# Layer 0 of a graph network: where ACT waits for its own count copy, and from which tick gathered blocks are summed

**Profiler page.** The page is one execution under the profiler, slowest core; times in us unless marked ns, Lnnn a source line. Parts: engine busy times, 40 slices in busy tenths (PEclk is TensorE's granted clock), DMA queues, the critical chain, the costliest instruction groups (busy, mean ns, idle before and its releaser), DMA issues.

```text
span 2453.7 us, 46383 instructions
## 1 busy us (share of the span) xinstructions
PE 2183.7 (89%) x14802; PEld 1337.3 (55%) x14802; DVE 1176.3 (48%) x3931; ACT 678.3 (28%) x1218; POOL 1693.6 (69%) x1735
## 2 busy tenths in 40 slices
PE   1589999999789999999999967999999999999998
PEld 0224444444344444445555545777777777777676
DVE  8867777777521111242333244444444444444443
ACT  4766666666420000020011033111111111111111
POOL 4467777777167777467777727777777777777775
PEclk9869999999999999999999987899999989998988
DMA  4278888988579989678888744444444444444442
GB/s 119 105 243 287 286 278 282 292 283 287 174 240 265 272 267 272 195 217 258 271 255 263 232 124 143 114 114 118 115 112 119 118 116 114 116 120 112 119 114 55
DMA packets 329388, 465.42 MB, mean 190 GB/s; under 512 B 36484, under 2 KB 278055, under 8 KB 322487
## 3 DMA queue, kind: packets, MB, share of 16 engines
q1 hardware_dynamic: 255656, 263.83, 36.9%
q0 software_dynamic: 66288, 135.86, 19.4%
q10 hardware_dynamic: 7200, 62.72, 6.5%
HBM read 378.63 MB, written 83.64 MB: 188 GB/s over the span
## 4 chain that ended last, share of the span: by engine, by line
PE 44%; POOL 23%; issue 12%; ACT 10%; DVE 6%; ACTq 2%; DMA 1%; DVEq 1%; POOLq 0%
PE bank L1039 28%; POOL gath L767 22%; ACT shared L847 9%; PE bank L1086 4%; PE bank L1014 2%; PE bank L1063 2%; PE bank L995 2%; PE bank L998 2%; ACTq L847 1%; DVE region L1519 1%; DMA gath<-table,src_sb 1%; PE bank L1244 1%; PE bank L1245 1%; DVE region L1593 1%; PE bank L1101 1%
## 5 line engine op out<-in xcount | busy, mean ns | idle before, releaser
L767 POOL DMA_INDIRECT gath<-table,src_sb x1641 | 1600.6, 975 | 576.8 <-issue 526.8
L1039 PE MATMUL bank<-region,parts 128*128 128x500 f16 (+2 forms) x4116 | 952.8, 369 | 8.9 <-DVE dense_sum L1485 8.8
L1039 PEld LDWEIGHTS bank<-region,parts 128*128 128x128 bf16 x4116 | 359.9, 97 | 373.1 <-issue 21.2
L847 ACT CAST shared<-bank 128x490 f32 x600 | 373.4, 622 | 187.0 <-ACT shared L847 139.8
L1477 DVE TENSOR_TENSOR acc<-acc,bank 128x31 f32 (+1 forms) x564 | 108.6, 193 | 508.6 <-PE bank L998 365.3
L1086 PE MATMUL bank<-shared,parts 128*128 128x384 bf16 x1890 | 349.9, 335 | 0.0
L1593 DVE TENSOR_TENSOR region<-bank,gath 128x384 f32<-128x384 f32 x260 | 144.6, 556 | 413.4 <-issue 207.5
L942 ACT ACTIVATE region<-region 128x384 f32<-128x384 f32 x260 | 135.8, 522 | 741.2 <-DVE region L1593 729.7
L995 PE MATMUL bank<-onehot,region 128*128 128x31 f32 x1662 | 235.7, 280 | 84.6 <-DVE onehot L1467 46.7
L995 PEld LDWEIGHTS bank<-onehot,region 128*128 128x128 f32 x1662 | 238.9, 208 | 123.2 <-ACT region L942 103.4
L1014 PE MATMUL bank<-region 128*128 128x490 bf16 x600 | 231.8, 397 | 49.0 <-ACT shared L847 30.0
(11 more groups left out here) (165 smaller groups left out, 1362.4 us busy)
## 6 DMA issues: line engine op xcount, KB each, us to landing
region<-counts SPq DMA_DIRECT2D x234, 625.0 KB
counts<-shared ACTq DMA_DIRECT2D x50, 1225.0 KB
region<-in_edge_T SPq DMA_DIRECT2D x138, 384.0 KB, 3.4
gath<-table,src_sb POOLq DMA_INDIRECT x1641
region<-counts SPq DMA_DIRECT2D x35, 500.0 KB
table<-parts SPq DMA_DIRECT2D x36, 384.0 KB, 2.6
shared<-in_src_row SPq DMA_DIRECT2D x17, 192.0 KB, 3.7
acc<-in_x SPq DMA_DIRECT2D x12, 256.0 KB, 5.3
```

The costliest lines, as they stand in the source:

```text
L767: pool.indirect_dma_start(out=(gath if l == 3 else gath_parts)[:, BT * place + j, :], out_offset=None, in_=table[l], in_offset=bass.Indire ...
L847: nc.scalar.copy(stage[:, g % 2, :, bass.ds(at, CW)], count_bank(t)).then_inc(counts_ready, 1)
L1039: mm = nc.tensor.matmul(sum_bank(ordinal)[:, 0:g * G].rearrange("p (b n) -> p b n", b=g), parts[:, hi, a, :], ring[:, q, 0:g, h * G:(h + 1 ...
```

**Timings so far.**

| | before |
|---|---|
| time, median of 3 runs | 2455.05 us |
| time of the profiled execution | 2455.64 us |
| its span | 2453.7 us |
| TensorE matmuls (PE), busy | 2183.7 us (89%) |
| VectorE (DVE), busy | 1176.3 us (48%) |
| ScalarE (ACT), busy | 678.3 us (28%) |
| GpSimd (POOL), busy | 1693.6 us (69%) |
| first and last count copy (L847) start | 72.8 and 650.1 us |
| first and last gather of layer 0 (L767) start | 118.9 and 618.1 us |

**Reference program.**

```python
def _sage_conv(x, src, dst, W_l, b_l, W_r):
    msg_sum = jax.ops.segment_sum(x[src], dst, num_segments=N)
    deg = jax.ops.segment_sum(jnp.ones((src.shape[0],), x.dtype), dst, num_segments=N)
    agg = msg_sum / jnp.maximum(deg, 1.0)[:, None]
    return agg @ W_l.T + b_l + x @ W_r.T
h1 = jax.nn.relu(_sage_conv(x, src, dst, W_l1, b_l1, W_r1))
h2 = jax.nn.relu(_sage_conv(h1, src, dst, W_l2, b_l2, W_r2))
h2 = h2 + h1
out = _sage_conv(h2, src, dst, W_l3, b_l3, W_r3)
...
# the second layer: messages = silu([nodes[src], edge_features] @ mw1 + mb1),
# summed by dst, then an update of the nodes
```

**Change tried.** Two things. In ACT's loop the value that gives the place of the next copy is worked out and held in a register (`snap`) right after the copy before it, and the wait for that copy, which was an instruction of its own ahead of the copy, is now carried by the copy itself. Reading the places of the next group moves behind the copy as well. And the sums of gathered blocks begin at tick 56 in place of 78, at the same distance: the last one moves from tick 593 to 571.

```diff
-BLOCK_FROM, BLOCK_NUM, BLOCK_DEN, BLOCK_TAIL = 78, 40, 9, 4
+BLOCK_FROM, BLOCK_NUM, BLOCK_DEN, BLOCK_TAIL = 56, 40, 9, 4
...
+                    def place_of(t):
+                        return act.snap(((three[t % GT // BT] >> (7 * (t % BT))) & (P - 1)).with_bounds(min_val=0, max_val=G - CW))
+
                     three = [places(k) for k in range(GT // BT)]
                     coming = []
+                    at = place_of(0)
                     for t in range(NC):
                         g = t // GT
-                        if t > 0 and t % GT == 0:
-                            three, coming = coming, []
-                        if t % GT in PLACES_AT and g + 1 < NG:
-                            coming.append(places((g + 1) * GT // BT + len(coming)))
-                        at = ((three[t % GT // BT] >> (7 * (t % BT))) & (P - 1)).with_bounds(min_val=0, max_val=G - CW)
                         if t % GT == 0:
                             after(act, counts_out[g % 2], 16 * (g // 2))
                         act.wait_ge(tile_counted, t + 1)
-                        after(act, counts_ready, t)
-                        nc.scalar.copy(stage[:, g % 2, :, bass.ds(at, CW)], count_bank(t)).then_inc(counts_ready, 1)
+                        counted = nc.scalar.copy(stage[:, g % 2, :, bass.ds(at, CW)], count_bank(t))
+                        if t > 0:
+                            counted._wait_ge(counts_ready, t)
+                        counted.then_inc(counts_ready, 1)
+                        if t % GT in PLACES_AT and g + 1 < NG:
+                            coming.append(places((g + 1) * GT // BT + len(coming)))
+                        if (t + 1) % GT == 0:
+                            three, coming = coming, []
+                        if t + 1 < NC:
+                            at = place_of(t + 1)
                         normalise_chunks(t)
                         if t % GT == GT - 1:
                             act.wait_ge(counts_ready, t + 1)
```

**Predicted.** ACT was taken to set the early pace, later a balanced load with TensorE next and gathers close behind; 4 + 13 = 17 us at best, 14 taken, gives 2441 us, 2431 to 2451 in 8 of 10 cases.

**After the run.**

| | before | after |
|---|---|---|
| time, median | 2455.36 us (4 runs) | 2432.9 us (4 runs, 2426.95 to 2435.28) |
| ratio to before | | 0.99, 95% interval 0.9876 to 0.9923 |
| profiled execution, its span | 2455.64 us, 2453.7 us | 2435.28 us, 2433.5 us |
| first count copy starts | 72.8 us | 78.0 us |
| last count copy starts | 650.1 us | 631.6 us |

The forecast was 2441 us: the direction was right, the size too small (14 us forecast, 22.5 us between the medians).

What follows compares the result with a forecast made beforehand.

Steps and rivals of the forecast that it cites:

- fuller DMA queues: At the end of the sum: of 17 us at best, 14 are taken, for the fuller DMA queues.
- the earlier sums: Layer 0, sums 22 ticks earlier: only moved, removing most of POOL's pause once its seven slots are full.
- the gap: Behind each ACT copy: register work of about 0.11 us leaves it, shrinking it from 0.30 to about 0.19 us.
- TensorE's 12.1 us of waits: Later counting, 400 us: TensorE's waits for ACT's copies; with 5.7 us for VectorE, about 3% of the tick to gain.
- The least interval that was forecast: ACT's copies in layer 0: least interval falls from 0.88 to about 0.77 us.
- The early stretch: Before dense steps, to about 163 us: ACT sets the pace; some 40 ticks save 0.11 us each, about 4 us.
- The balanced stretch: Later counting at 0.93 us a copy: load balanced, TensorE next; some 13 us of the 490 us left.
- head start: Gathers in layer 0: earlier sums give them about 10 us, so they need not hold back faster ticks.
- The rival that was named: Gathers and count transfers slow on nearly full DMA engines, tick stays 0.93 us: 2452 us; chance within 0.2%: 0.15.
- What follows the last copy: After layer 0's last count copy: stays as it is, so the gain in the counting passes to the end.

**Why the direction was right and the size wrong.**

In layer 0 ScalarE (ACT) copies 600 banks of counts, one in each of 600 ticks; the next copy waits for the one before. Beside that GpSimd gathers 117 blocks of edges, three gathers a block, into seven slots, and TensorE sums one block every 40/9 ticks. The prediction was 2441 us, 14 us faster: 4 us from a shorter gap behind each copy in the early ticks and 13 us in the later, balanced ones, less 3 us for fuller DMA queues, with the earlier sums as a help that costs nothing.

**The main cause.** The kernel is faster because the wait for the last count copy is carried by the next copy. With that edit alone, in the kernel before, it took 2412.35 us against 2455.17 us (ratio 0.9821); with everything else of the change but the wait as an instruction of its own it took 2455.14 us (0.9998). The other part, summing gathered blocks from tick 56 in place of 78, costs some 19 us of that: with ACT's new order (the wait on the copy, the next place worked out behind it) and sums still from tick 78 the kernel took 2413.87 us, with both 2432.9 us. So the measured 22.5 us are some 41.7 us gained and 19.0 us given back.

**The steps that failed** are three terms of the sum: the gap, of which 0.11 us were forecast to go where 0.19 to 0.27 went; TensorE's 12.1 us of waits, taken as the bound of the later gain, which was some 23 us; and the earlier sums, forecast to help the gathers, which cost 19 us. The errors have opposite signs: that the forecast missed by 8 us, and not by the 27 that lie between it and the kernel with ACT's new order alone, is luck.

**The gap behind a copy: mis-sized.** The prediction took the durations of the register operations, 0.11 us, off the gap of 0.30 us and left 0.19 as the wait's own. There is hardly any such remainder. With the wait as an instruction of its own the chain of waits shows nine short pieces in the gap, that instruction, two extractions, the address and the issue time around each, and they fill it (414.99 to 415.28 us in one case). Working out the place earlier in the source did not bring them ahead of the wait. With the wait on the copy they pass while the copy before still runs: four copies that took 2.52 us followed one another in 2.62 us, 0.03 us apart, others 0.11 on the mean. The least interval that was forecast, 0.77 us (from the median copy of 0.577 us; the mean is 0.62), was undercut: 27 copies in the 20 us from 140 us, 0.74 us each, with ACT's order alone.

The Trainium skill says in "Perfetto Trace Analysis", under "DVE / Act Engine Instruction", that an instruction for ACT itself is pushed into a wait queue and that the sequencer is then free for the next one, while under "Sequencer-only Instruction" the sequencer itself waits. The traces agree: with the wait on the copy ACT's wait for itself fell from 139.8 to 15.4 us, with the same number of register operations.

**The early stretch: 4 us forecast, about 19 measured.** The prediction allowed 0.11 us for some 40 ticks before TensorE's dense steps (its products of counts and features) begin. With ACT's order alone 126 copies were done from 100 to 200 us in place of 106. At the 100 / 106 = 0.94 us a copy of before, the 20 more are 19 us; 14 of the 20 were ahead by 160 us (77 copies for 63). The gap was larger than assumed, and the gain didn't stop when the dense steps began.

**The balanced stretch: 13 us forecast, about 23 measured with ACT's order alone.** The prediction read TensorE's 12.1 us of waits for ACT in 400 us as the most that could be had (on the 490 us to which it applied this, 15 us and not 13). From 200 to 600 us ACT's order alone did 448 copies in place of 424, 24 more at 0.94 us, 23 us. So the 12.1 us were no bound. ACT's own row of the kernel before, from 200 to 600 us, says who held the tick there (idle us, times):

```profile
  ACT shared L847: 99.2, 329
```

Ahead of 329 of the 424 copies ACT waited last for its own copy; with the new order alone it was 49 of 448, and 10.7 us. TensorE meanwhile looked nearly full, in the kernel before and with ACT's order alone:

```profile
200.00:600.00 400.00, 370.28 (x3021) 1.00 0.89 285
200.00:600.00 400.00, 377.28 (x3200) 1.00 0.92 297
```

Its busy time for a tick fell from 370.28 / 424 = 0.873 us to 377.28 / 448 = 0.842, with the same 7.1 matmuls a tick and the full clock in both. That is about 14 of the 23 us. So the modelled busy time of TensorE held slack that no row shows as a wait; what it consists of, no run isolates.

**The earlier sums: taken for a help, and they were the loss.** The prediction argued that they remove GpSimd's pause of 8.9 us and give the gathers a head start of about 10 us. But the faster copies alone reach tick 78 at 146.5 us in place of 156.4, just as the seven slots are full, and the pause shrinks to 0.85 us without the shift: from first to last start, 351 gathers took 478.9 us with sums from tick 78 and 480.0 us with sums from 56. With the whole change GpSimd issues without a break, 399.7 us of work and issue in 400, about 1.36 us a gather, 4.07 us a block. The last sum therefore comes some 485 us after the first gather, whichever tick it belongs to. With sums from 56 the 515 ticks from first to last sum are stretched over it, from 135.1 to 609.5 us, 0.92 us each; from 78 they take 146.5 to 602.2 us, 0.88 each, because the ticks before pass while the slots fill.

Summing earlier moves 22 ticks from there to behind the last sum, where everything waits for them: from the last gather's start to the last copy's it is 29.5 us with sums from 56, 19.1 from 67 and 11.3 from 78, and the kernels took 2432.9, 2419.54 and 2413.87 us. The difference of 18.2 us in the profiles is near the 19.0 us between the medians. The match is not as close as it looks: the two profiled executions are 21.5 us apart, 4.9 us of that because the one with sums from 56 began its copies late, which other kernels with the same code did not, and how much of this late start is in the median stays open. With a third of the gathers left out the kernel with sums from 56 took 2403.25 us, and TensorE never waited for a gather. In the kernel before, where a tick took 0.93 us anyway, the shift cost and gained nothing (2456.47 us, ratio 0.9998).

**The rival that was named** (gathers and transfers slow down, hold the tick at 0.93 us and leave 2452 us) was near the limit and wrong in its reason and its price: between the first and the last sum a tick took 0.92 us, but a gather with its issue hardly slowed, from 1.33 to 1.36 us. The limit stood in the prediction's own sum: a block of gathers takes 4.0 us, and 40/9 ticks at the forecast 0.90 us take 4.0 us as well, so the gathers were bound to be next. (The rival left 3 us of early gain, the sum had 4.)

**What follows the last copy** stayed, as predicted: 1803.6 us before, 1801.9 after, so the counting's gain passed to the end whole. The 3 us taken off for fuller DMA queues had no row behind them, and no run isolates them.

**What to carry to other kernels.**

Put a wait on the instruction that needs it, not ahead of the register work of that instruction; where an engine's idle time names the engine itself, read the short pieces in the chain of waits between two of its instructions, because they may be the whole gap. Moving a line of source or holding a value in a register need not move the work, and here it did not: look in the trace at where the register operations stand. And count how often an engine waits last for itself: here ACT did ahead of 329 of 424 copies and set the pace, though the engine that feeds it looked nearly full. Before work that is fed by a saturated queue is begun earlier, ask where the ticks go that this work doesn't hold: put them ahead of it, while its buffers fill, not behind it.

**What the runs showed of the hardware that was not expected.**

ACT began a copy that waits for the copy before it 0.03 us after that one's end where copies followed without a break (four copies, 2.52 us busy in 2.62) and 0.11 us on the mean in another such run, where 0.19 us had been forecast; the gap of 0.30 us was filled by the wait's own instruction and the register operations behind it. And 351 gathers of 128 rows kept their pace, 477.7 to 480.9 us from first to last start, in every run of all three gathers in which GpSimd waited for slots for less than 10 us in all, with the DMA engines about 0.9 busy from 200 to 600 us: a median of 0.947 us each with mostly 0.30 us before the next.
